# A fused audio tower on one core: VectorE steps of the tile loop recast or moved, all engines' stage orders redrawn, and separate signals for two copies

## The diff under test

The work of VectorE in the loop is cut or handed over, some TensorE work is arranged differently, and every engine's list has a new order. In particular:

- Rounding in both quantisations goes to ScalarE (`f_round`), and the factors for scaling back go to GpSimd (`dequantise`).
- Queries with the second bias, qw, are made on ScalarE from qr, in four instructions, with the difference of the biases.
- The relative scores are kept with heads outside and positions inside, where positions were outside.
- The key blocks of b have 4 copies of 128 in place of 8, and the score matmuls use half the rows each.
- The upper 64 channels of the pointwise product and of its pooling stand in both halves of the partitions.
- The copies of the transposed heads signal `a_or` and `a_orh`; `a_project` waits for the second alone.
- Several stages run one step later or earlier: a_normalise, f_silu, f_quantise_y, b_normalise and others.

```diff
@@ GpSimd
+            def dequantise(k, w):
+                def stage(m):
+                    pool.wait_ge(qsc_ready[k], m + 1)
+                    after_previous(pool, f_yr if k == "x" else f_yread, m)
+                    pool.tensor_tensor(out=dq[k][:, 0:1], in0=unit[k][:, :], in1=w, op=ALU.mult).then_inc(dq_ready[k], 1)
...
             overlapped(pool, (
-                (2, a_keep), (5, b_scale), (3, f_inv_sqrt_y), (1, t_inv_sqrt), (1, t_scale), (5, r_scatter),
-                (3, f_scale), (2, a_scale), (2, f_inv_sqrt_x)))
+                (4, f_dequant_y), (6, r_scatter), (4, f_scale), (3, a_scale), (5, b_scale), (3, f_inv_sqrt_x),
+                (3, f_dequant_x), (2, a_keep), (1, t_inv_sqrt), (1, t_scale), (3, f_inv_sqrt_y)))
@@ TensorE
             def t_pointwise(m):
                 pe.wait_ge(t_conv, m + 1)
-                for lo, hi, at in ((0, P, 0), (P, D, 2 * PAIRS)):
-                    dst = pt[0:hi - lo, at:at + 2 * PAIRS]
-                    mm(dst, c_wpw[:, 0, lo:hi], conv_lo[:, :, :].rearrange("p b s -> p (b s)"), stop=False)
-                    mm(dst[:, 0:PAIRS], c_wpw[:, 1, lo:hi], conv_hi[:, :], start=False, stop=False)
-                    last = mm(dst[:, PAIRS:2 * PAIRS], c_wpw[:, 2, lo:hi], conv_hi[:, :], start=False)
...
+                hi = [pt[b * KB:(b + 1) * KB, 2 * PAIRS:3 * PAIRS] for b in range(2)]
+                for b in range(2):
+                    mm(hi[b], c_wpw[:, 0, P:D], conv_lo[:, b, :], stop=False)
+                for b in range(2):
+                    mm(hi[b], c_wpw[:, 1 + b, P:D], conv_hi[:, :], start=False).then_inc(t_pw, 1)
...
             def a_project(m):
                 pe.wait_ge(a_xTr, m + 1)
-                after_previous(pe, a_or, 2 * m)
+                after_previous(pe, a_orh, m)
...
             def a_relative(m):
...
-                        last = mm(dst[:, 0:RW].rearrange("p (r h) -> p r h", h=HP)[:, :, hp], qr[r, hp, :], rk[r, hp, :])
+                        last = mm(dst[:, hp * REL:(hp + 1) * REL], qr[r, hp, :], rk[r, hp, :])
...
             def a_output(m):
-                pe.wait_ge(a_or, 2 * m + 2)
+                pe.wait_ge(a_or, m + 1)
+                pe.wait_ge(a_orh, m + 1)
...
             def b_scores(m):
...
-                for b in range(2):
-                    rows = slice(b * TP, (b + 1) * TP)
-                    for dst, kt, kbd, n in ((pb0, 0, kBD_lo, 2 * REP), (pb1, 1, kBD_hi, REP)):
-                        last = mm(dst[rows, 0:n * T].rearrange("p (h s) -> p h s", h=n), qT1[:, kt, rows],
-                                  kbd[:, :, b * TP:b * TP + T])
-                last.then_inc(b_s, 1)
+                groups = ((pb0, 0, 0, kBD_lo, slice(0, KB)), (pb1, 0, 0, kBD_lo, slice(KB, P)), (pb0, REP * T, 1, kBD_hi, slice(0, KB)))
+                for g, (dst, at, kt, kbd, r) in enumerate(groups):
+                    for b in range(2):
+                        rows = slice(b * TP, (b + 1) * TP)
+                        last = mm(dst[rows, at:at + REP * T].rearrange("p (h s) -> p h s", h=REP), qT1[r, kt, rows],
+                                  kbd[r, :, b * TP:b * TP + T])
...
             overlapped(pe, (
-                (1, t_transpose), (5, b_probs_transpose), (3, a_transpose_heads), (5, b_values), (3, a_output),
-                (5, b_transpose_o), (4, f_transpose_y), (2, a_transpose), (5, b_output), (4, f_down), (2, a_project),
-                (4, b_transpose), (2, a_relative), (4, b_project), (1, t_pointwise), (2, a_project_v),
-                (3, f_transpose_x), (4, b_transpose_qk), (2, a_scores), (3, f_project_up), (5, r_transpose),
-                (3, f_project_gate), (1, t_dft), (5, r_route), (4, b_scores), (2, a_probs_transpose), (1, t_dft_seq),
-                (2, a_values), (5, r_rank)))
+                (1, t_transpose), (3, a_transpose_heads), (5, b_transpose_o), (2, a_project), (4, f_transpose_y),
+                (5, b_output), (4, f_down), (3, a_output), (2, a_relative), (4, b_transpose), (1, t_pointwise),
+                (4, b_project), (2, a_scores), (2, a_project_v), (4, b_transpose_qk), (1, t_dft), (5, r_transpose),
+                (3, f_transpose_x), (4, b_scores), (1, t_dft_seq), (5, r_route), (2, a_probs_transpose),
+                (3, f_project_up), (3, f_project_gate), (5, r_rank), (4, b_probs_transpose), (2, a_values),
+                (4, b_values), (1, a_transpose)))
@@ ScalarE
+            def a_bias_qw(m):
+                act.wait_ge(a_qrr, m + 1)
+                after_previous(act, a_s, 2 * m)
+                for hp in range(HP):
+                    last = nc.scalar.activation(qw[:, hp, :], qr[:, hp, :], ACT.Identity, bias=bias_step[:, hp:hp + 1])
+                last.then_inc(a_qwr, 1)
...
+            def f_round(k, work, dst, done):
+                def stage(m):
+                    act.wait_ge(qsc_ready[k], m + 1)
+                    nc.scalar.activation(work, work, ACT.Identity, scale=qsc[k][:, 0:1], bias=magic[:, 0:1]).then_inc(rounded_of[k], 1)
...
+                    nc.scalar.activation(dst, work, ACT.Identity, bias=magic[:, 1:2]).then_inc(done, 1)
...
             overlapped(act, (
-                (1, t_copy_x), (5, b_copy_probs), (3, a_copy_heads_hi), (3, a_copy_heads_lo), (1, t_middle_tap),
-                (2, a_normalise_in), (5, b_copy_o), (4, f_copy_y), (2, a_copy_x), (4, b_normalise_in), (2, a_copy_k),
-                (3, f_normalise_in), (4, b_copy_x), (3, f_square_x), (2, a_copy_rel_odd), (2, a_copy_rel_even),
-                (4, b_copy_v), (5, r_normalise_in), (3, f_copy_x), (1, t_relu), (2, a_copy_v0), (4, b_copy_q),
-                (5, r_copy_x), (3, f_tanh_gate), (2, a_copy_v1), (2, a_expo), (1, t_copy_z), (3, f_square_y),
-                (2, a_copy_probs), (4, b_expo), (5, r_expo), (5, r_keep)))
+                (3, a_copy_probs), (5, b_copy_probs), (2, a_normalise_in), (4, f_square_y), (2, a_copy_x),
+                (1, t_copy_x), (3, a_copy_heads_hi), (1, t_middle_tap), (5, b_copy_o), (4, f_round_y),
+                (3, a_copy_heads_lo), (4, f_copy_y), (2, a_copy_k), (2, a_bias_qw), (4, b_normalise_in),
+                (2, a_copy_rel_odd), (2, a_copy_rel_even), (4, b_copy_x), (3, f_normalise_in), (3, f_square_x),
+                (4, b_copy_v), (1, t_relu), (5, r_normalise_in), (2, a_copy_v1), (2, a_copy_v0), (3, f_round_x),
+                (4, b_copy_q), (5, r_keep), (5, r_copy_x), (3, f_copy_x), (1, t_copy_z), (2, a_expo), (4, b_expo),
+                (5, r_expo), (3, f_tanh_gate)))
@@ VectorE
                 c.link(v.tensor_tensor(s0[:, :, :].rearrange("p (h a) s -> p h a s", h=HP),
                                        pa1[:, 0:H0 * T].rearrange("p (h a s) -> p h a s", h=HP, a=2),
-                                       rel_skew[:, :, :, :].rearrange("p a s h -> p h a s"), ALU.add))
+                                       rel_skew[:, :, :, :].rearrange("p a h s -> p h a s"), ALU.add))
...
-                v.tensor_tensor(kBD_lo[:, :, :], pb1[:, 0:P].unsqueeze(1).broadcast_to([P, 2 * REP, P]),
-                                c_blocks[:, :].unsqueeze(2).broadcast_to([P, 2 * REP, P]), ALU.mult)
+                v.tensor_tensor(kBD_lo[:, :, :], pb1[:, 0:P].unsqueeze(1).broadcast_to([P, REP, P]),
+                                c_blocks[:, :].unsqueeze(2).broadcast_to([P, REP, P]), ALU.mult)
...
             overlapped(dve, (
-                (1, t_convolve_1), (5, b_residual), (4, f_residual), (3, a_residual), (2, a_bias_q),
-                (1, t_convolve_2), (3, f_quantise_x), (4, b_rotate), (1, t_pool), (4, b_key_blocks),
-                (2, a_max_scores), (3, f_silu), (5, r_choose), (4, b_max_scores), (5, r_choose_one), (1, t_moments),
-                (2, a_normalise), (1, t_norm), (3, f_quantise_y), (4, b_normalise), (5, r_slots)))
+                (4, f_silu), (3, a_normalise), (5, b_normalise), (4, f_quantise_y), (1, t_convolve_1), (2, a_bias_q),
+                (5, b_residual), (4, f_residual), (1, t_convolve_2), (3, a_residual), (1, t_pool), (4, b_rotate),
+                (3, f_quantise_x), (4, b_key_blocks), (2, a_max_scores), (4, b_max_scores), (1, t_moments),
+                (5, r_choose), (5, r_choose_one), (1, t_norm), (5, r_slots)))
```

More of the change, by code:

```diff
@@ L123, in audio_tower @@
         half = sb("half", [P, 1])
-        c_eps = sb("c_eps", [P, 5])
+        magic = sb("magic", [P, 2])
+        c_eps = sb("c_eps", [P, 6])
         def lp(name, shape, dt=FP32):
@@ L143, in audio_tower @@
         conv_hi = lp("conv_hi", [P, PAIRS])
-        pooled = lp("pooled", [P, KT, 2, T])
-        hT = lp("hT", [P, KT, 2, TP])
+        pooled = lp("pooled", [P, 3, T])
+        hT = lp("hT", [P, 3, TP])
         z_sb = lp("z_sb", [P, 2 * D])
@@ L155, in audio_tower @@
         c_bias_q = lp("c_bias_q", [P, 2, HP])
+        bias_step = lp("bias_step", [P, HP])
         rk = lp("rk", [P, HP, REL])
@@ L165, in audio_tower @@
         v0 = lp("v0", [P, 2, HP, DV + 1])
-        rel_tok = lp("rel_tok", [P, 2, REL, HP])
```

(125 more changed lines are left out.)

81 lines of the change are left out of this document (36 added, 45 removed).

## What the kernel has to compute

```python
# 1 token mixer: depthwise conv of 7 taps, pointwise, relu, max over pairs, real part of a 2D FFT, layer norm
# 2 attention with relative positions, 8 heads (q/k of 64, v of 96)
content = einsum('bhtk,bhsk->bhts', q + r_w_bias, k)
rel     = relative_shift(einsum('bhtk,rhk->bhtr', q + r_r_bias, r_k))
attn    = softmax(content + rel)
# 3 feed-forward with ternary weights and quantised activations
scale = 127.0 / max(max(abs(x_norm)), EPS_Q)
x_q   = clip(round(x_norm * scale), -128, 127) / scale
y     = silu(gate) * up                       # then quantised in the same way, and projected down
# 4 rotary attention, 12 heads of 16 and 3 key heads
# 5 router of 8 experts, each token to the best one, silu(x @ w1) * (x @ w2) @ w3
```

## Where the time went without the edit

| | before |
|---|---|
| median of 3 | 1287.79 us (1283.11 to 1289.89) |
| the profiled execution | 1298.94 us, span 1297.1 us |
| TensorE busy | 1066.9 us (82%) |
| VectorE busy | 928.2 us (72%) |
| ScalarE busy | 728.9 us (56%) |
| GpSimd busy | 350.3 us (27%) |
| granted TensorE clock, mean | 0.915 |

### Its profile

How to read it: one execution, slowest core, us unless ns; L and a number is a source line. 1 busy time by engine, 2 the same in 40 slices (tenths; PEclk the granted TensorE clock), 3 DMA queues, 4 the chain that set the end, 5 groups by cost and what they waited for, 6 DMA issues and landing times.

```text
span 1297.1 us, 30154 instructions
## 1 busy us (share of the span) xinstructions
PE 1066.9 (82%) x9054; PEld 818.0 (63%) x9055; DVE 928.2 (72%) x2959; ACT 728.9 (56%) x2417; POOL 350.3 (27%) x968
## 2 busy tenths in 40 slices
PE   2658998888888888888888888888898652899995
PEld 1536666666666666666666666666666431788884
DVE  2347888888887888888888888888887542355553
ACT  2425766666666666666666666666666430333331
POOL 2012233323322222233332323323322112122222
PEclk9888999999999999999999999999999665899999
DMA  6053011111111111111111111111111004322211
GB/s 202 31 163 91 31 43 35 35 35 37 49 38 42 40 35 35 35 35 35 35 35 35 35 41 35 35 35 36 50 40 35 7 7 157 89 56 58 55 54 40
DMA packets 48910, 65.65 MB, mean 51 GB/s; under 512 B 6573, under 2 KB 39120, under 8 KB 48752
## 3 DMA queue, kind: packets, MB, share of 16 engines
q1 hardware_dynamic: 38656, 46.47, 11.4%
q0 software_dynamic: 4512, 12.52, 2.9%
q10 hardware_dynamic: 5712, 6.29, 1.7%
HBM read 36.61 MB, written 28.95 MB: 51 GB/s over the span
## 4 chain that ended last, share of the span: by engine, by line
issue 49%; DVE 18%; POOL 14%; PE 9%; ACT 5%; DMA 2%; POOLq 1%; SPq 1%; DVEq 0%; ACTq 0%
PE bank_a L566 3%; PE bank_b L566 2%; DVE conv_hi L1137 2%; DVE f_gate L1229 2%; DVE amax_y L1230 1%; POOL rstd_f L513 1%; DVE o L1211 1%; DVE conv_lo L1133 1%; PE bank_t L566 1%; POOL rstd_a L513 1%; POOL rstd_t L486 1%; POOL rstd_b L513 1%; POOL rstd_y L497 1%; POOL hold_a L526 1%; DVE res_b L1271 1%
## 5 line engine op out<-in xcount | busy, mean ns | idle before, releaser
L1133 DVE SCALAR_TENSOR_TENSOR conv_lo<-xT_lo,c_taps,conv_lo 128x248 f32<-128x248 f32 x192 | 90.2, 470 | 25.9 <-ACT conv_hi L900 16.3
L491 POOL TENSOR_TENSOR var_y<-ssq_y,c_eps 128x1 f32<-128x1 f32 x32 | 6.1, 190 | 357.2 <-ACT f_sq L1000 357.2
L978 ACT ACTIVATE b_in<-res_b,norm_shift_f,rstd_f 128x192 f32<-128x192 f32 x32 | 17.5, 546 | 120.0 <-POOL norm_shift_f L516 120.0
L1029 ACT ACTIVATE p<-bank_b,max 128x62 f32<-128x62 f32 x384 | 80.6, 337 | 6.1 <-DVE max L1308 6.1
L566 PE MATMUL bank_a<-e_xT,w_now 128*128 128x128 f32 x544 | 70.5, 284 | 12.1 <-DVE e_gate L1420 9.0
L1299 DVE TENSOR_TENSOR kBD_lo<-bank_b,c_blocks 128x1024 f32<-128x1024 f32 x32 | 39.2, 1224 | 56.3 <-PE bank_b L569 56.3
L566 PE MATMUL bank_a<-c_wv,a_xT 64*64 64x384 f32 (+1 forms) x512 | 78.7, 500 | 0.1
L566 PEld LDWEIGHTS bank_a<-e_xT,w_now 128*128 128x128 f32 x544 | 64.9, 196 | 21.4 <-DVE w_now L1416 11.0
L1415 DVE COPY w_now<-w_sb 128x512 f32 x34 | 14.5, 427 | 86.8 <-PE bank_a L566 78.4
L566 PE MATMUL bank_a<-c_wo,oT 128*128 128x192 f32 x384 | 74.9, 347 | 1.9 <-ACT oT L866 1.9
L566 PE MATMUL bank_a<-a_xT,c_wq 64*128 64x128 f32 (+1 forms) x512 | 74.8, 288 | 1.6 <-ACT a_xT L866 1.6
(11 more groups left out here) (259 smaller groups left out, 3138.9 us busy)
## 6 DMA issues: line engine op xcount, KB each, us to landing
rel_scores<-rel_tok SPq DMA_DIRECT2D x32, 492.0 KB, 2.6
rel_skew<-rel_scores SPq DMA_DIRECT2D x64, 124.0 KB, 2.8
x_tok<-in_x SPq DMA_DIRECT2D x32, 187.5 KB
e_rest<-routed SPq DMA_DIRECT2D x34, 97.0 KB
e_tok<-routed SPq DMA_DIRECT2D x34, 96.0 KB, 1.9
routed<-pad_rows SPq DMA_DIRECT2D x8, 386.0 KB, 2.9
w_sb<-in_w ACTq DMA_DIRECT2D x1, 3072.0 KB, 12.2
w_sb<-in_w ACTq DMA_DIRECT2D x2, 1024.0 KB, 13.9
```

The costliest lines, as they stand in the source:

```text
L978: nc.scalar.activation(dst, src, ACT.Identity, scale=rstd[k][:, :], bias=shift[k][:, :]).then_inc(done, 1)
L1029: last = nc.scalar.activation(p1[:, h, 0:T], src[:, at * T:(at + 1) * T], ACT.Exp, bias=max1[:, h:h + 1])
L1133: c.mark(v.scalar_tensor_tensor(conv_lo[:, :, :], xT_lo[:, :, k:k + PAIRS], c_taps[:, 0, k:k + 1], conv_lo[:, :, :], ALU.mult, ALU.add))
```

## Forecast, written ahead of the run

The prediction took VectorE as close to full before and TensorE as the bound after: 26.2 us busy plus 1.9 us idle, a 28.1 us step. Saving 2.7 us over 32 tiles, 86 us, gave 1202 us, range 1160 to 1250 us.

## Measured

Change in run time: -5.2%.

The kernel after takes 1221.91 us (median of 4 runs, 1218.11 to 1224.34), the kernel before 1288.39 us (median of 4): a ratio of 0.948, with a 95% interval of 0.945 to 0.951. That is 66.5 us less. The time is inside the forecast range; why it fell is another matter.

The account below looks back on a forecast made before the run.

Parts of the forecast that it names:

- VectorE is close to full, and freeing it frees the step: Steady loop: VectorE, 83% busy with hardly more than 3 us of true waits, falls from 25.7 to about 22 us per tile.
- TensorE loses 1.1 us by cheaper matmuls, and its idle time falls from 3.5 to 1.9 us: Steady loop, per tile: score matmuls save 0.5 us, pointwise product and transform 0.6 us; TensorE busy 26.2 us, idle 1.9 us.
- ScalarE gains about 3 us: Steady loop: work taken over from VectorE raises ScalarE's busy time per tile by about 3 us, to 23.3 us.
- From the step to the time: Whole kernel: 2.7 us saved per tile over 32 tiles gives 86 us; first fill, drain and experts stay.
- The rival: Steady loop: a bank turn or signal no longer fits, step grows 0.6 us, time 1307 us; chance of slower 0.08.

## Looking back

### Why the time was right and the reason was not

**The main cause is TensorE's clock.** In the kernel before, TensorE waited in each tile 1.17 us for b_in, the normalised input of the rotary attention, and 0.62 us for the copied keys, and then ran at half its clock for about 3 us. The product for query, key and value took 2.29 us there and 1.24 us in the kernel after, and the first pointwise product 1.03 and 0.58 us. With nothing changed but 12 small extra matmuls per tile in these waits, the clock stays up and the time falls by 37.5 us, from 1290.3 to 1252.9 us. The change as a whole gave 66.5 us. With the new lists TensorE's stages stand in another order around these waits, and the clock stays up with no filling, also with the moved work back on VectorE (1242.2 us). The clock is thus the largest part that was isolated. From there a chain of kernels leads to the one after: with the work made cheaper, 1251.9 us; with the new lists in place of the filled old ones, 1242.2 us; with the work moved off VectorE, about 1222 us. The step of the steady loop goes along this chain from 30.73 us to 29.10, 28.92, 29.21 and 28.35 us, so of its 2.38 us the clock has 1.63 us; the 10 us of the new lists beside the clock lie outside the steady loop and are not explained. The parts depend on this order: without the filled waits the cheaper work gave 22 us, and 1 us with them.

**VectorE is close to full, and freeing it frees the step.** This is the step of the prediction that failed. The prediction read 83% busy, short gaps and only 3 us of true waits as the signs of a full engine. But 2.0 us of those waits were for key transposes that stood behind TensorE's slow stretch; with the clock up they shrank to 0.36 us, and the same VectorE work ran at 88% in a step of 29.10 us instead of 30.73 us. VectorE still had a part in TensorE's waits: by the trace, b_in came late because its statistics stand behind other work in VectorE's list. Less work alone did not cure that: with the cheaper work in the old lists TensorE still waited 1.3 us per tile for b_in. The work moved to ScalarE and GpSimd was worth 20 us in the new lists, and in the old lists the same move (in the one placing tried) made the kernel slower by 140 us, 1407.7 against 1267.9 us: TensorE waited 3.5 us per tile for rounded tiles that came later than its list supposed.

**TensorE loses 1.1 us by cheaper matmuls, and its idle time falls from 3.5 to 1.9 us.** Two errors of the sum met here and cancelled. TensorE's busy time per tile fell by 2.0 us, from 27.3 us (354.8 of 400 us, times 30.73) to 25.3 us (356.6 of 400, times 28.35), mostly because its clock no longer fell, which the forecast did not price at all; the 0.94 stood in the row it used. With the waits filled and nothing else changed, the product for query, key and value alone fell by 1.05 us, and the wide pointwise products by 0.64 us (23.8 us over 13 tiles to 16.6 us over 14). The cheaper matmuls gave 0.6 us and not 1.1 us: the score matmuls fell by 0.4 us (21.5 us over 13 tiles to 17.3 us over 14), near the 0.5 us foreseen, and the upper channels of the pointwise product by 0.4 us (15.8 to 11.4 us), but the transform, with three products per tile in place of two, took 0.2 us more (18.9 to 23.5 us). Idle time fell only to 3.1 us: TensorE still waits for the normalised b_in (0.78 us), for the exponentials (0.66 + 0.37 us) and for the copied heads (0.53 us), all from ScalarE. So the step came to 28.35 us where 28.1 us was forecast, by another road; that the time lies in the range is in part luck.

**ScalarE gains about 3 us.** It gained 3.7 us per tile (266.9 of 400 us times 30.73, to 340.9 of 400 times 28.35). Each moved piece costs more there than it did on VectorE: qw 1.28 us and not 0.68, rounding y 1.54 and not 0.91, rounding x 1.00 and not 0.57. The Trainium skill, "ScalarE: Activation LUTs", under "What ACT_TABLE_LOAD costs", gives an instruction with one per-partition operand 280 ns plus 0.833 ns per element, an estimate of 706 ns for 512 elements; the trace has 722 ns for the second rounding step of y, which is of this form.

**From the step to the time.** The forecast multiplied 2.7 us by 32 tiles, 86 us. In the traces the 31 steps from the first transpose of b_in to the last take 944.3 us before (110.3 to 1054.6) and 875.5 us after (114.3 to 989.8), 68.8 us less, and 66.5 us were measured. The trace of the kernel before is of an execution some 10 us above its median, so the 68.8 us are rather too much.

**The rival.** The prediction named a turn of signals that no longer fits as the way to a slower kernel, and priced it at 0.6 us per tile. The mechanism is real and far dearer. The copies of the transposed heads now have a signal each, and TensorE's projection waits for one of them alone. With the projection again waiting for both copies of the transposed heads, the kernel after takes 1396.2 us, 5.8 us more per tile: TensorE waits 3.7 us longer for the other copy, and behind that wait, at a granted clock of 0.50, the product for the queries takes 2.05 us instead of 1.13 us. Without the separate signal the new lists, as they stand, are 106 us slower than the kernel before.

### What to carry to other kernels

Read the granted clock before counting work: a value of 0.94 over a loop can be a 3 us stretch at half speed in every tile, and filling the wait ahead of it with idle matmuls is a cheap test of what it costs. An engine that is 83% busy is not full until its remaining waits are shown not to come from another engine's delay. Where every engine goes by a fixed list, moving work and reordering the lists are one change: the same move gained 20 us with lists made for it and lost 140 us in the old ones, in the one placing that was tried.

### What the runs showed of the hardware

In the kernel before, the clock fell after waits that were short: none over 1.17 us, with TensorE busy 0.25, 0.44 and 0.53 in the three microseconds before. With the new lists and the moved work back on VectorE, TensorE waited 1.53 us for b_in, directly behind dense products, and the granted clock stayed at 1.00. With the old lists and the cheaper work alone, TensorE waited 1.40 and 0.62 us in one tile and the clock stayed at 1.00, and as long in another and it fell to 0.50. So the length of one wait does not decide it, and what exactly does was not settled. The Trainium skill, "TensorE: Matmul & The Clock Gate", under "What's actually happening", says that the array's clock is gated to one of two rates by how busy it has lately been; the windows, at 0.50 or 1.00 apart from the microseconds in which it changes, agree.
